# Splitting the experts' and attention's weights in later slots, and places ahead of the shared expert's addition

### Which function is being tuned?

```python
# _L0_ffn_ref: routed experts (8 of them, top 2) plus a shared one
scores = jax.nn.softmax(xf @ gate_w.T, axis=-1)
_, idx = lax.top_k(scores + gate_b, K)
w = jnp.take_along_axis(scores, idx, axis=-1)
h = jax.nn.silu((jnp.einsum('td,edh->teh', xf, w1) + b1) * (jnp.einsum('td,edh->teh', xf, w3) + b3))
oe = jnp.einsum('teh,ehd->ted', h, w2) + b2
y = jnp.einsum('te,ted->td', rw, oe)          # rw holds w at idx, else 0
z = _expert(xf, sw1, sb1, sw3, sb3, sw2, sb2)
return (y + z).reshape(shape)
...
x = x + 0.5 * _L0_ffn_ref(_layernorm(x), ...)
x = x + _L0_attn_ref(_layernorm(x), ...)
x = x + 0.5 * _L0_ffn_ref(_layernorm(x), ...)
```

### What was edited?

The experts' up weights are split in slots 21, 22 and 26 in place of 6, 8 and 12, and the attention's in slots 34 to 40 in place of 15 to 22. The down weights stay in slot 10; their split is now the second, and the experts' the third, to count up `w_hi`, and the waits on it follow. In the first mixture's `PREP` table `place` stands ahead of `residual`, both still in slot 18.

```diff
@@ PREP[0]
-         act_b=14, order=14, rank=15, select=16, down=17, prefix=17, residual=18, place=18,
+         act_b=14, order=14, rank=15, select=16, down=17, prefix=17, place=18, residual=18,
@@
-WEIGHTS = dict(last_a=0, high_a=1, low_a=3, last_e=6, high_e=8, high_down=10, low_e=12, norm_s=15, fold_s=16, bias_s=17, high_s=18, low_s=22)
+WEIGHTS = dict(last_a=0, high_a=1, low_a=3, high_down=10, last_e=21, high_e=22, low_e=26, norm_s=34, fold_s=35, bias_s=36, high_s=37, low_s=40)
@@ TensorE, prep "down"
                     if i == 0:
-                        pe.wait_ge(w_hi, 3)
+                        pe.wait_ge(w_hi, 2)
@@ VectorE, weights "low_e"
-                    dve.wait_ge(w_hi, 2)
+                    dve.wait_ge(w_hi, 3)
```

### What did one profiled run look like?

How to read it: one execution, slowest core, us unless ns; L and a number is a source line. 1 busy time by engine, 2 the same in 40 slices (tenths; PEclk the granted TensorE clock), 3 DMA queues, 4 the chain that set the end, 5 groups by cost and what they waited for, 6 DMA issues and landing times.

```text
span 1121.7 us, 20999 instructions
## 1 busy us (share of the span) xinstructions
PE 959.5 (86%) x6008; PEld 856.3 (76%) x6008; DVE 799.8 (71%) x2461; ACT 643.4 (57%) x1219; POOL 545.2 (49%) x552
## 2 busy tenths in 40 slices
PE   2756579989999899999999999999998988799940
PEld 1546468989998777877878787878878888799940
DVE  5887888665578677798887878786667765455853
ACT  4222146546776678576767676867455555477720
POOL 1177655540277437760505050505052677777772
PEclk9877799999999999999999999999899999899985
DMA  9311233234455211110101010101212333433765
GB/s 373 123 47 53 88 89 105 93 118 135 125 166 147 74 43 45 50 38 3 38 3 37 1 39 1 39 1 39 58 44 58 84 92 87 126 111 109 235 200 188
DMA packets 65150, 98.24 MB, mean 88 GB/s; under 512 B 14000, under 2 KB 48432, under 8 KB 64368
## 3 DMA queue, kind: packets, MB, share of 16 engines
q1 hardware_dynamic: 47760, 61.34, 17.7%
q0 software_dynamic: 17280, 35.56, 10.1%
HBM read 51.36 MB, written 49.48 MB: 90 GB/s over the span
## 4 chain that ended last, share of the span: by engine, by line
PE 64%; DVE 17%; issue 7%; ACT 5%; POOL 3%; DMA 2%; SPq 2%; POOLq 0%; DVEq 0%; ACTq 0%
PE accs L509 4%; PE rp L509 4%; PE rp L623 4%; PE accs L511 4%; PE accs L510 4%; PE rp L510 4%; PE rp L511 4%; PE rp L625 4%; PE rp L624 4%; PE m L515 3%; PE rp L567 3%; PE rp L568 3%; PE rp L613 3%; POOL ys L1388 3%; PE accs L641 3%
## 5 line engine op out<-in xcount | busy, mean ns | idle before, releaser
L1364 POOL DMA_INDIRECT xs<-xn,idx x256 | 259.2, 1013 | 378.8 <-DVE idx L1111 278.0
L1409 POOL DMA_INDIRECT yg<-ys,row x128 | 131.7, 1029 | 113.2 <-DMA ys<-yo 66.9
L1388 POOL DMA_INDIRECT ys<-v_lf,ids x156 | 150.9, 967 | 65.1 <-issue 43.6
L1215 DVE TENSOR_TENSOR es_l<-rp,es_h 128x256 fp32r<-128x256 f32 x156 | 65.9, 422 | 119.3 <-ACT u L817 118.9
L898 ACT ACTIVATE ua<-rp 128x1024 f32<-128x1024 f32 x64 | 65.5, 1024 | 119.6 <-PE rp L511 118.6
L623 PE MATMUL rp<-wb,es_h 128*128 x312 | 115.3, 369 | 9.4 <-issue 7.7
L808 ACT ACTIVATE es_h<-rp 128x256 fp32r<-128x256 f32 x156 | 59.6, 383 | 107.5 <-PE rp L625 101.8
L509 PE MATMUL accs<-a_h,v_h 128*128 128x512 f32 x256 | 105.6, 413 | 6.4 <-DVE gate L1324 4.5
L511 PE MATMUL accs<-a_l,v_h 128*128 128x512 f32 x256 | 102.7, 401 | 0.0
L510 PE MATMUL accs<-a_h,v_l 128*128 128x512 f32 x256 | 102.4, 400 | 0.0
L625 PE MATMUL rp<-wb,es_h 128*128 x312 | 101.9, 327 | 0.0
(11 more groups left out here) (211 smaller groups left out, 2848.5 us busy)
## 6 DMA issues: line engine op xcount, KB each, us to landing
xld<-xs SPq DMA_DIRECT2D x78, 130.0 KB
xld<-xs SPq DMA_DIRECT2D x78, 128.0 KB
ys<-yo SPq DMA_DIRECT2D x78, 128.0 KB, 2.1
yz<-ys SPq DMA_DIRECT2D x32, 256.0 KB, 4.3
X<-x SPq DMA_DIRECT2D x8, 512.0 KB, 16.6
xs<-xn,idx POOLq DMA_INDIRECT x256
out<-X SPq DMA_DIRECT2D x16, 256.0 KB, 3.1
ys<-v_lf,ids POOLq DMA_INDIRECT x156, 2.5
```

What stands on the lines that cost most here:

```text
L1364: gp.indirect_dma_start(out=xs[g.k], out_offset=at, in_=xn_tile(i, t, g.width), in_offset=None)\
L1388: gp.indirect_dma_start(out=ys[TILES[f][m][0].k], out_offset=at, in_=tile(leaving(m), k), in_offset=None)\
L1409: gp.indirect_dma_start(out=yg[:, at % 4, q, j, :], out_offset=None, in_=ys[g.k], in_offset=place)\
```

### What were the times without the change?

| | us |
|---|---|
| median of 3 runs | 1121.58 (1121.55 to 1123.42) |
| the profiled execution | 1123.53 |
| its span | 1121.7 |
| PE busy | 959.5 (86%) |
| DVE busy | 799.8 (71%) |
| ACT busy | 643.4 (57%) |
| POOL busy | 545.2 (49%) |

### Did it help?

Change in run time: +0.41%.

The changed kernel took 1127.26 us (median of 20 runs, 1121.98 to 1130.47), the kernel before 1122.10 us (20 runs beside them, 1117.24 to 1126.06): ratio 1.0041, 95% interval 1.0030 to 1.0052, slower by 3.4 to 5.8 us. The profiled execution took 1127.34 us, that of before 1123.53 us.

A forecast was written before the change was run, and what follows sets the result against it. VectorE's instruction stream was taken to bound the batches' preparation up to about 140 us, TensorE the rest; front -0.3, prefix waits +1.2 and experts +0.3 us summed to +1.2 us, 1122.8 us, range 1119.3 to 1126.0.

The forecast's parts named there:

- The sign of the sum: Whole kernel: slower, +1.2 us; chances 0.20 faster, 0.52 the same, 0.28 slower.
- the move of the attention's weights: Front: the fold leaves the first batch, +2.07 us in the pause ahead of the first residual, -0.81 us for ws_l.
- the place's order among the experts: Among the experts: residual about 1.1 us later, where TensorE already waits 2.8 us in two places; +0.3 us or more.
- ws_l's subtraction: Front: ws_l's 0.81 us on VectorE, now on the path, falls into a later pause, -0.81 us.
- The clock's part: First batch: first down product at its successors' slower pace, pause ahead of the residual 1.27 towards 3.34 us, +2.07 us.
- The experts' up weights: First batch: 7.75 us leave VectorE's path, both subtractions return 6.17 us in slots 21 and 26, 1.58 us stay saved.
- the strongest way to the other side: Start: moved subtractions (half of 6.17 us soaked up by VectorE's pauses) or earlier scatters shorten it; about 1119.5 us.
- The place ahead of the residual, front part: Front: VectorE waits for the prefix too, +0.2 to 0.3 us in each of five batches, +1.2 us.
- The scatters' earlier start: Before the first expert turn: scatters start up to 8 us earlier, but TensorE's own queue holds the turn too; counted nothing.

The follow-up runs named there:

- the place alone: The kernel before with only the place put ahead of the residual, all weights where they were: 1126.00 us, ratio 1.0026 (1.0014 to 1.0038).
- the weights alone: The changed kernel with the residual put back ahead of the place, so only the weights moved: 1125.21 us, ratio 1.0026 (1.0014 to 1.0038).

### Why was the prediction wrong?

The forecast was no clear change, most likely +1.2 us (1122.8 us, 1119.3 to 1126.0); measured were 1127.26 us, above that range, and a ratio of 1.0041 (1.0030 to 1.0052). The sign of the sum held. Two of its costs were much too small: the move of the attention's weights (+1.3 us forecast, 3.4 us measured at the first expert turn) and the place's order among the experts (+0.3 us, 2.8 us by the ratio). A wait for a buffer and a restart at the lower clock were missing from it; one gain was larger and one cost smaller than forecast. Three places in the traces serve as marks: the first expert turn (TensorE's first transpose of an expert's tile, 140.04 us before, 141.31 after), the second expert group's table (239.34 and 241.71 us), and the 32nd tile's low part (259.81 and 264.18 us).

**Main cause: the attention's weights, moved into slots 34 to 40.** With these alone put back, and all else left changed, the kernel took 1124.4 us, 1.0012 of before (1.0001 to 1.0024, an interval clear of the changed kernel's), and the first expert turn came at 137.90 us, not at 141.31 us: 3.4 us. With the residual alone put back ahead of the place it took 1125.2 us, 1.0026 (1.0014 to 1.0038), a smaller gain and not clear of the changed kernel's interval. Put on the kernel before alone, the same order cost 1.0026 as well, so the parts do not simply add. The prediction had a net +1.3 us for them: +2.07 for the first down product at the lower clock and -0.81 for ws_l's subtraction falling into a pause. The clock's part was right in kind: the fold is TensorE's product that works the normalisation's scale and bias into the attention's weights, and without it ahead the first eight of the sixteen pairs of matmuls of the first down product took 0.63 us (1.2 GHz) and not 0.39 us (2.4 GHz), and VectorE restarted 6.67 us behind its last normalisation and not 4.95: 1.72 us for the 2.07 of the forecast. But by the third batch only 0.28 us of that was left, since the kernel with the weights in the old slots does its own attention work on VectorE in between. The other 2.9 us arise in the fourth batch, between the third and the fourth restart of VectorE behind a down product:

- The wait on a bank (one of PSUM's buffers), which the prediction did not see at all. The fold holds one of the two large buffers of PSUM, the memory that TensorE writes to, until VectorE's `bias_s` reads it, and that stands behind `times_a`, which multiplies the shared expert's first product. TensorE idled 2.67 us until then, and VectorE later waited 1.34 us for the result. The trace names it, and with the same stages in slots 39 to 46 it was gone: VectorE went from its third restart behind a down product to the fourth in 21.2 us and not in 23.7 us. That move also put `bias_s` back into a pause, so no run takes the wait away alone. The Trainium skill, Perfetto Trace Analysis, section Matmuls, says that independent groups of matmuls should rotate through different PSUM banks, so that emptying one overlaps the next group; the 2.67 us are what it costs here when a third user steps into a rotation of two.
- `norm_s` and `bias_s` themselves, 0.26 and 0.73 us in a stretch in which VectorE has no pause. The prediction credited ws_l's 0.81 us as hidden in a later pause, and forgot that `bias_s`, hidden before, came out into the open.
- Of the remaining 0.6 us, 0.44 lie between the last normalisation and the restart, which took 6.67 and not 6.23 us.

**The experts' up weights: the sign right, the forecast gain too small.** The prediction kept 1.58 us, the wait for the load, and gave back both subtractions in full. With the attention's weights in place and the place first, the first turn came 2.14 us ahead of before; the place alone made it 0.50 us later, so by the difference the up weights gave 2.6 us. Between the same two kernels the lead at VectorE's first restart was 8.8 us and not the 7.75 forecast, 0.5 us of it in a down product that ran wholly at full clock; behind that 6.2 us were given back, as forecast. Nothing was soaked up in VectorE's pauses: the strongest way to the other side, half of the 6.17 us hidden, did not happen (in the changed kernel VectorE's lead on before fell from 7.0 to 4.9 to 1.7 us over the first three restarts, 5.3 us, and the two subtractions less ws_l's 0.7 us make 5.4).

**The place ahead of the residual, front part: too large.** Forecast +1.2 us over five batches, measured +0.50 us at the first expert turn with this change alone. The wait for the prefix, the product that `place` reads, is there (1.58 us in place of 1.27, 3.77 in place of 3.34), but the delay grew to 0.84 us at VectorE's fifth restart and no further. With the weights moved it is not seen: the place first or second, the turn came at 141.31 or at 142.41 us, and the later of the two executions had started 0.7 us late.

**The place ahead of the residual, among the experts: the term that was mis-sized.** Forecast "+0.3 us or more". With the order changed in batches 4 to 7 alone, the kernel lost 1.0 us up to the second group's table and another 2.3 us behind it, and took 1125.7 us against 1123.2, ratio 1.0025 (1.0011 to 1.0039). The loss that stays is in the eighth batch (0.7 us); 0.3 us of the sixth were back by 226 us. In the eighth the residual ends at 236.22 us in the changed kernel, and the next turn on TensorE, which wants the same buffer, starts at 236.36 us. The profile names no wait for the residual there. In the chain of waits of the changed kernel TensorE's own issue gap, time in which the engine waited for nothing that the profile shows, then lies open behind the turn:

```profile
236.48 0.29 PE rp L613 x2
...
236.77 0.35 issue
...
237.12 0.42 PE rp L623
```

Before, the residual ended at 233.44 us and that turn started at 234.72 us, with no such gap. That the later residual opened it is argued from these times; that the order of place and residual costs it, the run with batches 4 to 7 shows. The prediction took its price from two waits of TensorE for the residual, 2.8 us together. These lie at 885 and 942 us, in the second mixture, which the change does not touch, and they are the same after; it did not ask where in the first mixture the new lateness would land.

**The second group's restart: left out.** That table sets free eight fills and behind them the loads of the second group, while TensorE runs dry. In the changed kernel the issue of the fills took 8.67 us and not 8.20 us, TensorE waited 2.12 us for the first load and not 1.45 us, and 1.4 us behind its restart its clock fell to 1.2 GHz: the next three transposes took 0.85 us and not 0.49 us. Of the 2.0 us that the changed kernel lost between the table and the 32nd tile, 0.4 us are the later restart and 1.6 us follow it, in the stretch with the lower clock. The eight profiles fall into two kinds: waits of 1.45 to 1.70 us for that load (before, twice; the weights alone; the attention's weights in slots 39 to 46) with full clock behind the restart, and waits of 2.12 to 3.88 us (the four others, all with the place first) with half of it. This orders them, but no run changed that wait alone, so what decides the clock there is argued and not shown.

Two things speak against the wait's length as the whole cause. Two tiles earlier, in every one of the eight profiles, TensorE waited 1.75 to 2.03 us for VectorE; behind this the clock fell in six of them and not in two (the place alone, and the attention's weights back), and just these two, 1.6 us quicker by that, had the longest waits for the load, 3.88 and 3.07 us. And the clock's changes are not tied to the order of work alone: in the four profiles with the weights in their old slots it first fell at 38.73, 38.81, 39.01 and 39.73 us, ahead of anything in which they differ. Whether such shifts decide between the two kinds, no run tested. The Trainium skill, TensorE: Matmul & The Clock Gate, section HAM oscillation, describes a wait for a transfer behind which the next tile starts cold. The rows agree in part: the lower clock comes behind such a wait, but in the changed kernel the first matmuls of the tile, up to 258.4 us, were still at full clock.

**The scatters' earlier start** was counted as nothing, and no run shows it to be worth anything: the first batch's row numbers are ready 8.2 us earlier in the changed kernel, the fourth's 0.2 us later.

**The sum as measured.** In the profiles: 1.3 us at the first expert turn, 1.1 us more to the table, 2.0 us more at the restart, 4.4 us in all; the ratio gives 3.4 to 5.8 us. What happens behind 870 us (6.9 us, then 3.8 us at the end) stays open: two profiles of the kernel before differ there by up to 2.1 us one way and 0.6 us the other. The split into parts is read from single profiles, with the parts taken back in one order. Open as well is the kernel with the attention's weights in slots 39 to 46: its landmarks lie at most 0.8 us behind those of before and its profiled span is 1119.1 us, yet its median is 1.0025 (1.0007 to 1.0043). Its profiled execution was the fastest of twelve that ran from 1120.9 to 1130.2 us, at mean granted clocks of 0.949 down to 0.938.

### What carries over to other kernels?

When work is moved in a software pipeline, ask not only whether the engine that does it is idle in the new place, but which buffer it holds there, who is next in that buffer's rotation, and what stands ahead of the release in the releasing engine's stream: a product of 1.02 us held a buffer and idled TensorE 2.7 us. Where a pause belongs to two engines waiting in turn, filler work can also be what kept TensorE's clock up; look at the duration of the matmuls behind it before moving it. Read where in the kernel a counted wait lies before taking it as a price. Follow the delay of a change of order to the next stage that starts from empty (a table, a group's first load): here 2.3 of 3.3 us came behind it.

### What did the runs show of the hardware?

- The same program, profiled twice, repeated within 0.3 us at the landmarks up to 847 us, the changes of TensorE's granted clock included, while whole executions scatter over 1117 to 1126 us. That is not the resolution of a single profile: four profiles whose order of work was the same up to there had VectorE's first line 1133 at 29.80, 29.94, 30.01 and 30.66 us. A difference below 0.9 us between two profiles may be one of executions; the distance between two places within one profile is surer.
- With the fold (1.92 us at 1.2 GHz) just ahead of it, the first down product ran its pairs at 0.39 us; without it the first half of them took 0.63 us.
- More waiting for a load, 2.12 us or more in place of 1.45 to 1.70 us, went with a fall of TensorE's clock to 1.2 GHz 0.2 to 1.4 us behind the restart and 1.2 to 1.6 us of loss. Waits of 1.75 to 2.03 us for VectorE, two tiles earlier, went with such a fall in six profiles and without one in two.
